# Second batch's searches beside the routed tiles: first one ended earlier, three tiles to each of the rest

**Trace summary.** The page is one execution under the profiler, slowest core; times in us unless marked ns, Lnnn a source line. Parts: engine busy times, 40 slices in busy tenths (PEclk is TensorE's granted clock), DMA queues, the critical chain, the costliest instruction groups (busy, mean ns, idle before and its releaser), DMA issues. The chain is left out here.

```text
span 433.1 us, 8318 instructions
## 1 busy us (share of the span) xinstructions
PE 356.2 (82%) x2634; PEld 276.6 (64%) x2638; DVE 290.4 (67%) x766; ACT 229.3 (53%) x416; POOL 116.1 (27%) x169
## 2 busy tenths in 40 slices
PE   0959989999998577687978989979758798999950
PEld 0737645555554465454978878867644598999950
DVE  1755489999999866677598898645656822454224
ACT  2035477788889477634478777356753222333310
POOL 6360111111110000002445655330000155667340
PEclk9999999999999889688999999986957989999995
DMA  6910000000000000101757667410010098788714
GB/s 141 261 38 0 2 1 1 2 0 2 2 2 2 1 2 0 50 1 39 254 152 208 188 182 205 148 32 2 0 48 0 13 272 259 227 273 236 238 32 145
DMA packets 33035, 39.61 MB, mean 91 GB/s; under 512 B 7564, under 2 KB 18564, under 8 KB 32996
## 3 DMA queue, kind: packets, MB, share of 16 engines
q1 hardware_dynamic: 27600, 31.81, 24.7%
q0 software_dynamic: 3216, 6.21, 5.6%
q10 hardware_dynamic: 2180, 1.09, 0.9%
HBM read 33.99 MB, written 5.11 MB: 90 GB/s over the span
## 5 line engine op out<-in xcount | busy, mean ns | idle before, releaser
L1222 PE MATMUL pb<-rb,wt 128*128 128x128 f32 x736 | 90.2, 276 | 2.5 <-issue 1.3
L1222 PEld LDWEIGHTS pb<-rb,wt 128*128 128x128 f32 x736 | 85.9, 192 | 3.4 <-ACT rb L663 1.8
L438 POOL DMA_INDIRECT rb<-rows_scratch,rows_from x46 | 44.3, 964 | 155.0 <-DVE rows_to L1098 129.6
L1145 DVE TENSOR_TENSOR rb<-silu,pb 128x512 f32<-128x512 f32 x46 | 31.4, 683 | 51.5 <-ACT silu L671 51.2
L1222 PE MATMUL pb<-qk,qs 128*128 128x512 f32 x128 | 61.8, 609 | 2.3 <-ACT el L521 1.3
L445 POOL DMA_INDIRECT y_scratch<-rb,rows_to x46 | 45.1, 981 | 51.0 <-DVE rb L1153 48.9
L1222 PE MATMUL pb<-w,rb 128*128 x368 | 50.2, 280 | 9.3 <-DVE rb L1153 9.2
L671 ACT ACTIVATE silu<-pb 128x512 f32<-128x512 f32 x46 | 27.3, 593 | 52.6 <-PE pb L1222 52.1
L554 ACT ACTIVATE early<-s_all,kguess 128x1024 bf16<-128x1024 f32 x40 | 46.0, 1150 | 13.1 <-DVE kguess L848 9.4
L1222 PEld LDWEIGHTS pb<-w,rb 128*128 128x128 f32 x368 | 44.7, 192 | 12.9 <-issue 12.9
L1322 PE MATMUL pb<-ident,el 128*128 128x128 f32 x256 | 37.7, 296 | 10.4 <-DVE el L975 8.8
(11 more groups left out here) (233 smaller groups left out, 573.9 us busy)
## 6 DMA issues: line engine op xcount, KB each, us to landing
wt<-in_L_ffn_w_e_dram SPq DMA_DIRECT2D x92, 256.0 KB
x_sb<-y_scratch SPq DMA_DIRECT2D x16, 128.0 KB, 3.6
rows_scratch<-x_sb SPq DMA_DIRECT2D x4, 256.0 KB, 2.4
out_dram<-x SPq DMA_DIRECT2D x8, 128.0 KB, 2.3
rb<-rows_scratch,rows_from POOLq DMA_INDIRECT x46
y_scratch<-rb,rows_to POOLq DMA_INDIRECT x46, 3.6
x_sb<-in_L_attn_x_dram ACTq DMA_DIRECT2D x1, 512.0 KB, 6.5
x_sb<-in_L_attn_x_dram SPq DMA_DIRECT2D x1, 512.0 KB, 7.5
```

The costliest lines, as they stand in the source:

```text
L438: pool.indirect_dma_start(out=rows_in[:, n % 4, :], out_offset=None, in_=rows_d[b], in_offset=bass.IndirectOffsetOnAxis(ap=rows_from[:, b, ...
L1145: dve.tensor_tensor(gu_r[:, n % 2, :], silu[:, j % 3, :], bank_of(2 + n % 2), ALU.mult).then_inc(q["r_gu"], 1)
L1222: return pe.matmul(out, lhsT, rhs, start=start, stop=stop)
```

**Old kernel.**

- time, median of 3 runs: 434.57 us (432.95 to 435.91)
- profiled execution: 435.12 us, span 433.1 us
- granted TensorE clock, whole span: 0.932
- busy share PE, DVE, ACT, POOL: 82%, 67%, 53%, 27%
- first batch's routed stage, 210 to 287 us: busy PE, DVE, ACT: 67.86, 62.65, 53.24 us of 77.00
- its products (DVE L1145): first, last start: 211.87, 284.30 us
- a routed tile of the second batch on the chain of waits: 2.68 us PE L1222 and 0.11 us PE L1496
- DVE L868 (`eight`), L859 (`keep`), L873 (`strike`), one: 1.22, 1.28, 1.21 us
- DVE L1153 (`y_rows`), one: 0.28 us
- ACT L554 (`count`), one: 1.15 us
- granted clock, 280 to 290, 290 to 300, 300 to 312 us: 0.93, 0.55, 1.00

**Task.**

```python
def sparse_global_attention(x, qkv_w, scale):          # x: 2 x 1024 x 128, head size 32
    q, k, v = split(x @ qkv_w, 3)
    scores = einsum('bsh,bth->bst', q, k) * scale
    kth = top_k(scores, 102)[..., -1:]                 # a tenth of 1024 keys
    return softmax(where(scores >= kth, scores, -1e9)) @ v

def memory_head(x, bank, proj_w, out_w, out_b):
    x_proj = x @ proj_w
    weights = softmax(einsum('bsh,mh->bsm', x_proj, bank))     # 64 memory rows
    return concatenate([x_proj, einsum('bsm,mh->bsh', weights, bank)]) @ out_w + out_b

h = layernorm(x) * (1 + ca) + sa
x = x + ga * (concatenate([local, sparse, memory, prediction]) @ warboss_w + warboss_b)
h = layernorm(x) * (1 + cb) + sb
# 8 experts of 128 x 512, two chosen for each row, and 8 shared ones of width 64
x = x + gb * (0.5 * shared(h) + 0.5 * routed(h))
```

**Patch.** The second batch's first search is now finished within the shared stage of the first batch, on VectorE between the last product and the output rows of the shared experts; the counting part of the next search is done there as well, on ScalarE. The seven searches that are left take three routed tiles each. In the loop `y_rows` now stands right behind the tile's product, ahead of the searching steps, and each `eight` right behind the `keep` or `strike` it follows. In the second batch's sparse tail TensorE does the memory products before the first tile's transposes instead of after them.

```diff
--- before.py
+++ after.py
@@ -253,13 +253,11 @@
 
         gate_bank, up_bank, down_bank = (0, 1, 6), (2, 3, 7), (4, 7)
         turned_bank, flag_bank = ((0, 1), (5, 6)), (7, 1)
-        SEARCHED = (0, 2, 5, 7, 10, 12, 15, 17)
-        FOUND, CHECKED = 20, RT - 1
+        FOUND, CHECKED = RT - 2, RT - 1
 
         def searching(j):
 
-            group = max(k for k, first in enumerate(SEARCHED) if first <= j)
-            return group, j - SEARCHED[group], 3 if group == NT - 1 else SEARCHED[group + 1] - SEARCHED[group]
+            return divmod(j, 3)
 
         def landed(n):
 
@@ -675,25 +673,23 @@
                     turn_in(b, j)
                 for j in range(RT):
                     silu_rows(b, j)
-                    if search:
-                        group, step, steps = searching(j)
-                        t = NT + 1 + group
-                        beside = group < NT - 1 and step < steps
-                    else:
-                        beside = False
+                    group, step = searching(j)
+                    t = NT + 2 + group
+                    beside = search and t < TT
                     if beside and step == 0:
                         spread(t)
-                    if beside and steps == 2 and step == 1:
-                        count(t, 1)
                     if j + 2 < RT:
                         turn_in(b, j + 2)
                     if beside:
-                        count(t, 2 if steps == 2 and step == 1 else step)
+                        count(t, step)
 
             sparse_tail(0)
             second_norm(0)
             for g in range(NG):
                 shared(0, g, NT)
+            spread(NT + 1)
+            for r in range(3):
+                count(NT + 1, r)
             routed(0, search=True)
             act.preload_act_table(ACT.Exp)
             sparse_tail(1)
@@ -1135,6 +1131,15 @@
                 invert(b)
                 for k in (6, 7):
                     shared_product(b, k, guessed)
+                if guessed is not None:
+                    keep(guessed)
+                    guess(guessed + 1)
+                    eight(guessed, 0)
+                    move(guessed + 1, 0)
+                    strike(guessed)
+                    move(guessed + 1, 1)
+                    eight(guessed, 1)
+                    threshold(guessed)
                 shared_out_rows(b, 1)
 
             def product_rows(b, j):
@@ -1163,20 +1168,22 @@
                 for j in range(RT + 2):
                     if j < RT:
                         product_rows(b, j)
-                    group, at, steps = searching(j) if search else (0, 3, 0)
-                    n = NT + group
-                    more = n + 1 < TT
-                    if at == 0:
+                    if j >= 2:
+                        y_rows(b, j - 2)
+                    group, at = searching(j)
+                    n = NT + 1 + group
+                    beside, more = search and n < TT, n + 1 < TT
+                    if beside and at == 0:
                         if more:
                             guess(n + 1)
                         keep(n)
-                    elif at == 1 and at < steps:
+                        eight(n, 0)
+                    if beside and at == 1:
                         if more:
                             move(n + 1, 0)
                         strike(n)
-                        if more and steps == 2:
-                            move(n + 1, 1)
-                    elif at == 2 and at < steps:
+                        eight(n, 1)
+                    if beside and at == 2:
                         if more:
                             move(n + 1, 1)
                         threshold(n)
@@ -1184,14 +1191,6 @@
                         rows_good(1)
                     if search and j == CHECKED:
                         full_search(1)
-                    if j >= 2:
-                        y_rows(b, j - 2)
-                    if at == 0:
-                        eight(n, 0)
-                    elif at == 1 and at < steps:
-                        eight(n, 1)
-                        if steps == 2:
-                            threshold(n)
                     if combined is not None and 6 <= j < 6 + NT:
                         combine(combined, j - 6)
 
@@ -1424,8 +1423,8 @@
                 else:
                     pe.wait_ge(q["r_y"], RT * b)
                     pe.wait_ge(q["mt_ev"], b + 1)
+                    memory_product(b)
                     stage(b, 0, 0, "t")
-                    memory_product(b)
                 stage(b, 1, 1, "tp")
                 with pe.Fori(1, NT // 2) as i2:
                     for s in range(2):
```

**Outcome.** The kernel now needs 1.6% less time.

The changed kernel takes 428.35 us (median of 4 runs, 426.83 to 429.19) against 434.75 us (4 runs) before: ratio 0.9843, 95% interval 0.9807 to 0.9879, or 6.4 us less. The prediction was 429.7 us, with a range of 425.5 to 432.5.

A forecast was written before the change was run, and what follows sets the result against it. VectorE and ScalarE, sharing a loop of routed-tile work and threshold searches, were taken as the bound. Loop -3.0, start +0.9 and memory products -2.8 summed to -4.9: 429.7 us, range 425.5 to 432.5.

The forecast's parts named there:

- The loop: First batch's routed tiles beside the second batch's threshold searches: 75.8 us before, 72.8 after, a gain of 3.0.
- the third step of a group of three tiles: In the routed loop: stays tied to ScalarE's last count, now 0.2 us later behind the scaling; 9.6 us a group.
- the two ends of the chain of groups: First and last of the loop's seven groups of three, counted like the others at 9.6 us each, 67.2 in all.
- the sum: Loop account: before, 67.4 us for 20 tiles plus 8.4 for three free; after, 67.2 plus 5.6 for two free.
- The start: Ahead of the routed tiles: the moved search fills idle time, but the first tile's turn-in starts about 0.9 us late.
- The tail: Second batch's sparse tail: memory products moved ahead of the first transposes bring back 1.3 to 3.3 us; 2.8 taken.
- if the clock stays up they cost nothing: Sparse tail: memory products run while the first mask is made; at an upheld TensorE clock about 3.3 us come back.
- the cost of 0.2 us a group: Routed loop, scaling first: the third step's count comes 0.2 us later, behind the scaling, making a group 9.6 us.

**Why the prediction was right, and where its steps missed.**

**The main cause of the outcome.** The change gained 6.4 us (434.75 to 428.35), in two parts. The first is the search schedule beside the first batch's 23 routed tiles: from the first to the last tile's product on VectorE it went from 72.43 to 68.61 us, of which 0.84 is given back ahead of the first tile. With the new schedule alone the kernel took 431.45 us (ratio 0.9935), with 67.58 us for the same stretch: 2.6 us less from giving each search three tiles, 2.2 less from ending the first one early. Scaling each tile's result ahead of the searching steps (scaling first, below) then adds 1.0. The second part is the second batch's sparse tail (masked softmax times values): 33.04 to 29.88 us from the last routed product to the square root of the norm. There TensorE had run 8.8 us at a granted clock of 0.50, and now the clock is low (0.57) for 4 us only. This comes with scaling first: with that edit alone the tail took 28.21 us, at a clock of 1.00. That the clock is what shortens it, a run without any new order shows. With the order of before and TensorE's wait filled by 16 products that nobody reads, the clock stayed at 1.00 and the kernel took 432.47 us (ratio 0.9932, 0.9906 to 0.9959). With the memory products behind the first transposes, as before, the stretch from these transposes to the square root took 27.7 to 28.0 us in the two traces with the low clock and 24.1 us in all four with the clock at 1.00.

**The loop: the gain 0.8 us too small, the account half right.** The prediction gave the loop a gain of 3.0 us; it was 3.82. It said that the third step of a group of three tiles stays tied to ScalarE's last count, which stands ahead of the next silu, and that scaling the results first makes a group 0.2 us longer there, as the count comes later. A group did go from 9.40 to 9.62 us (9.35 with the schedule alone). But its third step hardly changed, from 2.79 us in most groups to 2.84; the two searching steps grew by 0.1 us each, from 3.30 and 3.27 to 3.40 and 3.39. In each of them VectorE's search for eight maxima (`eight`) now stands right behind the operation whose result it reads and starts 0.13 us later than the scaling did in that place. Nor was the third step tied to the count before: the silu started at 228.01, just behind the end of TensorE's products for it (227.97), and 0.26 us after the count's last line. Afterwards those products end 1.6 us ahead of the silu (229.14), and it starts 0.09 us after that line. So scaling first did free TensorE in this step, and the count took its place at once. With scaling first alone and the old groups the loop got longer, 73.49 us. The terms that were mis-sized are the two ends of the chain of groups, each taken at 9.6 us: the first group took 9.24, and the last one, which has no next search to count for, 7.99 (11.25 with the tile behind it, where the sum had 12.4). Taken to the start of the last tile, the sum had 73.0 us before and 70.0 after, and 72.43 and 68.61 were measured.

**The start: right.** The search placed into VectorE's and ScalarE's idle time ahead of the routed tiles was said to delay the first tile by 0.9 us; it was 0.84. The first tile's turn-in, its scaled copy on ScalarE, stands behind the third count. In the loop this brings more than it costs: with eight searches kept in the loop but spread over groups of three, the loop took 69.79 us, 2.2 more than with one of them ended early. That it pays in the whole kernel isn't shown, as the run with all eight kept took 429.27 us, with a tail of 30.27 us at a clock of 1.00.

**The tail: the total near by luck, the step wrong.** The prediction put 2.8 us down to moving the memory products ahead of the first transposes; the tail gained 3.16. But that move is not what gains it. Moved alone it shortened the tail by 1.8 us, to 31.23. The step that failed is "if the clock stays up they cost nothing": they first wait 1.29 us for ScalarE's copy of the memory weights, and then hold up the first transposes by about 1.5 us. In the changed kernel with the memory products put back, the tail took 28.21 us, 1.67 less, and the kernel 427.14 us (ratio 0.9795, with an interval that overlaps that of the change). So in the traces the move that was to bring 2.8 us cost 1.7 here, and a part of the change that was priced as a cost alone brought the gain; that the two errors nearly cancel is luck.

**Not seen at all: what scaling first does at the end of the loop.** The prediction gave it only the cost of 0.2 us a group. Behind the loop's last tiles it takes the scaling of tile 20 out from behind the check whether any threshold is still missing (the full search), and with it a wait of 0.93 us on TensorE. With scaling first alone the clock then stayed at 1.00 as long as TensorE worked in the tail, although a wait of 1.78 us for the first mask remained; the tail took 28.21 us and the kernel 430.21 us. Of the 4.8 us, 1.2 are the first transposes' earlier start and 3.6 the clock. On top of the new schedule scaling first does the same: 33.21 us with the schedule alone, 28.21 with both. These savings don't add: against 434.81 us the schedule, scaling first and the memory products alone gained 3.4, 4.6 and 3.3 us, 11.2 in sum, and together it is 6.4. In the traces the loop and the start do add up (-4.0 us by the schedule and +1.1 by scaling first, against -3.0 together), and the tail doesn't: +0.2, -4.8 and -1.8 alone, against -3.2 together. The tail's low clock can be saved only once, and the memory products in their new place give back some of it.

The Trainium skill, in "TensorE: Matmul & The Clock Gate", section "What's actually happening", says that a gate passes either half or all of the array's clock, by how busy TensorE has been lately. By that rule, work which nobody needs can pay when it keeps the clock up. The trace agrees, with a granted clock of 0.50 (1.2 GHz) or 1.00 (2.4 GHz) inside the stretches, and with 2.1 us gained by filler.

**What stays open.** Each tail was seen in one trace only, and executions of one kernel differ. Of the changed kernel's four, two had a mean granted clock of 0.94 and took 426.8 and 427.8 us, and two had 0.93 and took 428.9 and 429.2; the one traced is the fastest. With scaling first alone, seven of ten took 429.5 to 431.2 us and three about 434. That gap of 3.7 us is near the 3.6 that a low stretch costs, but the three had a mean clock of 0.935 to 0.936 and the seven 0.937 to 0.944, so the cause is not shown. Why one pair of waits was followed by a low clock and another wasn't stays open too. That the loop would shorten if the last count stood behind the next silu, or if `eight` were kept apart from the operation that it reads, wasn't tried.

**What to carry to other kernels.**

In a loop that several engines pass work through, ask at each step what released the next tile, and what would have released it right behind that. Before the change, a third tile's silu waited for TensorE, but ScalarE's count would have let it go less than 0.2 us earlier; freeing TensorE handed the step to the count, and the step stayed at 2.8 us. Waits of 1 to 2 us on TensorE can cost more in the stage that follows than their own length; here a wait of 0.93 us went and the next stage took 3.6 us less from its first transposes on. Look at the granted clock of the next stretch before pricing a reorder, and count the waits that the new order itself brings (here 1.29 us for a copy). Parts that gain through the same clock don't add up, so the whole is to be measured, and each part taken out of it as well as put in alone: the memory products' move shortened the traced tail by 1.8 us in the kernel before and made it 1.67 us longer in the changed one.

**What the runs showed of the hardware that was not expected.**

- Waits of 0.93 and 1.87 us, with 1.15 us of products between them, were followed by 8.8 us at a granted clock of 0.50. A single wait of 1.78 us at the same place was followed by none in the traced executions (scaling first alone; memory products put back), and neither were waits of 2.31 and 1.78 us with about 3.1 us of products between them (all eight searches in groups of three).
- Adding 3.7 us of products to the wait made the kernel faster by 0.7%, with 128x128 transposes at 1.04 us for eight instead of 1.94.
- A product of 128x128 with 128 float32 columns took nearly twice the time of a transpose of that size (16 products in 3.74 us, or 0.23 each; eight transposes in 1.04, or 0.13) and is two records in the trace, which is why the filler was twice as long as planned.
- On VectorE a maximum over 1024 columns that reads the result of the operation just ahead started 1.32 us after it, where an operation that reads something else had started 1.19 us after it.
